# Transposing the rows of x and h by DMA instead of TensorE in a gated cross-attention block

**Trace summary.** One profiled execution on the slowest core, in us unless ns is written; L12 is line 12 of the kernel. 1 busy time (PEld: TensorE's weight loads), 2 busy tenths in 40 slices (PEclk: granted clock), 3 DMA queues, 4 the chain that ended last, 5 costly groups with the idle time before them and its releaser, 6 DMA issues.

```text
span 431.0 us, 9589 instructions
## 1 busy us (share of the span) xinstructions
PE 415.3 (96%) x3561; PEld 324.5 (75%) x3561; DVE 312.1 (72%) x831; ACT 231.9 (54%) x478; POOL 176.2 (41%) x263
## 2 busy tenths in 40 slices
PE   7888999999999999999999999999999999999995
PEld 7786898959885599855997579966897569756952
DVE  4688989889988485845948469475958478585684
ACT  3566589947943258603595047834684047713720
POOL 8524305010562665056620586017420684049170
PEclk9999999999999999999999999999999998999999
DMA  8898130103010113101310004101200022001101
GB/s 276 311 367 227 33 88 4 46 3 111 23 28 27 37 59 76 41 2 43 117 46 7 0 27 135 47 4 55 58 5 5 2 60 75 2 1 45 50 2 54
DMA packets 24252, 28.00 MB, mean 65 GB/s; under 512 B 14888, under 2 KB 15112, under 8 KB 23688
## 3 DMA queue, kind: packets, MB, share of 16 engines
q1 hardware_dynamic: 23768, 21.03, 17.5%
q10 hardware_dynamic: 432, 6.30, 3.8%
HBM read 19.40 MB, written 3.67 MB: 54 GB/s over the span
## 4 chain that ended last, share of the span: by engine, by line
PE 65%; DVE 14%; POOL 8%; ACT 5%; SPq 4%; issue 2%; DMA 2%; DVEq 0%; POOLq 0%; ACTq 0%
PE bank L1612 17%; PE bank L1614 17%; PE bank L1613 17%; SPq L498 3%; PE bank L1591 2%; PE bank L1656 2%; PE bank L1642 2%; PE bank L1623 2%; DVE probs L1133 2%; DVE top L1130 2%; DVE w_slots L1027 2%; POOL w_slots L665 1%; POOL probs L679 1%; POOL w_slots L671 1%; DMA VB<-v_sb 1%
## 5 line engine op out<-in xcount | busy, mean ns | idle before, releaser
L1612 PE MATMUL bank<-hT,w_slots 128*128 128x224 f16 x384 | 100.3, 261 | 0.1
L1613 PE MATMUL bank<-hT,w_slots 128*128 128x224 f16 x384 | 100.2, 261 | 0.0
L1614 PE MATMUL bank<-hT,w_slots 128*128 128x224 f16 x384 | 100.2, 261 | 0.0
L665 POOL TENSOR_TENSOR w_slots<-b_sb,tile_coefs 128x512 f32<-128x512 f32 x39 | 41.1, 1053 | 119.6 <-DMA tile_coefs<-coefs 117.5
L1614 PE MATMUL bank<-w_slots,act 128*128 128x512 f16 x168 | 63.7, 379 | 0.0
L1613 PE MATMUL bank<-w_slots,act 128*128 128x512 f16 x168 | 63.7, 379 | 0.0
L1612 PE MATMUL bank<-w_slots,act 128*128 128x512 f16 x168 | 63.7, 379 | 0.0
L970 ACT ACTIVATE h<-x,ln_r 112x512 f32<-112x512 f32 x16 | 13.0, 814 | 91.1 <-POOL ln_r L709 91.1
L679 POOL TENSOR_TENSOR probs<-probs,sum_rec 112x512 f32<-112x512 f32 x30 | 30.5, 1048 | 48.5 <-DVE sum_rec L1144 48.5
L1166 DVE SCALAR_TENSOR_TENSOR tile_rows<-bank,tile_coefs,tile_rows 128x512 f32<-128x512 f32 x39 | 28.3, 749 | 17.9 <-PE bank L1614 12.9
L1612 PEld LDWEIGHTS bank<-hT,w_slots 128*128 128x128 f16 x384 | 38.9, 101 | 1.0 <-issue 0.3
(11 more groups left out here) (228 smaller groups left out, 975.8 us busy)
## 6 DMA issues: line engine op xcount, KB each, us to landing
w_slots<-w ACTq DMA_DIRECT2D x2, 3072.0 KB, 12.7
x_sb<-x SPq DMA_DIRECT2D x8, 448.0 KB, 3.7
xr<-x SPq DMA_DIRECT2D x8, 448.0 KB, 4.2
out<-tile_rows SPq DMA_DIRECT2D x14, 256.0 KB, 2.0
ctx_sb<-ctx_rows SPq DMA_DIRECT2D x32, 64.0 KB, 3.3
VB<-v_sb SPq DMA_DIRECT2D x128, 4.0 KB, 1.8
w_slots<-wq SPq DMA_DIRECT2D x1, 1024.0 KB, 6.3
w_slots<-wo SPq DMA_DIRECT2D x1, 1024.0 KB, 8.5
```

What stands on the lines that cost most here:

```text
L665: g.tensor_tensor((b2_part if e else b2_sum)[:, u, :], b2_sb[:, e, :], tile_coefs[:, turn.tiles[u] % ROW_TILES, e:e + 1].broadcast_to([P, ...
L1612: t.matmul(dst, left(0), right(0), start=start and i == 0, stop=False)
L1613: t.matmul(dst, left(0), right(1), start=False, stop=False)
L1614: last = t.matmul(dst, left(1), right(0), start=False, stop=stop and i == len(pairs) - 1)
```

**Starting point.**

- median of three runs: 433.2 us (432.02 to 434.89)
- the profiled execution's own time: 432.67 us
- its span in the profile: 431.0 us
- TensorE matmuls busy: 415.3 us, 96%
- VectorE busy: 312.1 us, 72%
- ScalarE busy: 231.9 us, 54%
- GpSimd busy: 176.2 us, 41%
- granted TensorE clock, mean: 0.994 of full speed

**Reference program.**

```python
x = x + tanh(g_xattn) * attention(layernorm(x), ctx, ctx, w_q, w_k, w_v, w_out, mask)
x = x + tanh(g_ffn) * experts(layernorm(x), gate_w, gate_b, w1, b1, w2, b2)

# experts(h): x is (32, 56, 512), three experts of 512 x 512, two of them chosen per sequence
router_input = concatenate([h, mean|h text| / mean|h vision|])      # per token
top_val, top_idx = top_k(softmax(router_input @ gate_w + gate_b), 2)
pre = einsum('bsd,edf->ebsf', h, w1) + b1
act = stack([tanh(pre[0]), gelu(pre[1]), silu(pre[2])])
expert_out = einsum('ebsf,efd->ebsd', act, w2) + b2
```

**Modification.** The normalised rows are rounded and subtracted in token order, straight from SBUF, into x16 and h16 (112 tokens by two halves of 512 fp16 numbers). SyncE then issues one transposing DMA for each half duo, [112, 1024] to [128, 8, 112], into xnT and hT. Only the first duo's xn still goes over TensorE. xn is written over x_sb, so the next load of x waits for the low halves. Queries come behind the first down product in the middle turns. In the last turn the down product 2 comes behind W instead of ahead of it. The last down product of a turn takes bank 4 instead of 7.

```diff
-    [("ctxT", 6, "next"), ("S0", 0, "this"), ("S1", 1, "this"), ("hT0", 4, "prev"), ("hT1", 5, "prev")]
+    [("ctxT", 6, "next"), ("S0", 0, "this"), ("S1", 1, "this")]
...
-    + [("O0", 0, "this"), ("O1", 2, "this"), ("xT0", 1, "next"), ("xT1", 3, "next"), ("vnorm", 4, "next"), ("late", 7, "third")]
+    + [("O0", 0, "this"), ("O1", 2, "this"), ("vnorm", 4, "next"), ("late", 7, "third")]
...
-    + [("W0", 0, "this"), ("W1", 2, "this"), ("dn4", 5, "prev"), ("dn5", 7, "prev"), ("norms_down", 7, "prep")]
+    + [("W0", 0, "this"), ("W1", 2, "this"), ("dn4", 5, "prev"), ("dn5", 4, "prev"), ("norms_down", 7, "prep")]
...
-        xn = sb("xn", [U, 2, DM])
-        xnT = sb("xnT", [P, 2, KC, 2, U], F16)
+        xn = x_sb
+        x16 = sb("x16", [U, 2, 2, DM], F16)
+        xnT = sb("xnT", [P, 2, 2, KC, U], F16)
...
+        abs_junk = sb("abs_junk", [P, 2, DM], BF16)
+        h_abs = abs_junk[0:U]
         h_sum = sb("h_sum", [U, 2])
-        hT = sb("hT", [P, 2, KC, 2, U], F16)
+        h16 = sb("h16", [U, 2, 2, DM], F16)
+        hT = sb("hT", [P, 2, 2, KC, U], F16)
...
                 def load_rows():
-                    sp.wait_ge(xn_ready, 2 * (D + 2))
+                    sp.wait_ge(xT_lo, 2 * (D + 1))
                     carried(sp)
                     sp.dma_start(x_sb[:], x_v[D + 2]).then_inc(x_loaded, 16)
...
                     load_context(D + 2)
-                    if turn.kind != "lead":
-                        load_rows()
+                def turn_next_x():
+
+                    before = turn_of(D - 1)
+                    sp.wait_ge(bank_full[BANK["Q1"]], before.before("Q1") + 1)
+                    carried(sp)
+                    for u in range(2):
+                        sp.wait_ge(xT_lo, 2 * D + u + 1)
+                        carried(sp)
+                        sp.dma_start_transpose(xnT[:, u].rearrange("p s k t -> p (s k) t"),
+                                               x16[:, u].rearrange("p s d -> p (s d)")).then_inc(xT_moved, 16)
+
+                def turn_rows():
+
+                    if turn.prev:
+                        sp.wait_ge(bank_full[BANK["up5"]], turn.before("up5") + 1)
+                        carried(sp)
+                    for u in range(2):
+                        sp.wait_ge(hT_lo, 2 * D + u + 1)
+                        carried(sp)
+                        sp.dma_start_transpose(hT[:, u].rearrange("p s k t -> p (s k) t"),
+                                               h16[:, u].rearrange("p s d -> p (s d)")).then_inc(hT_moved, 16)
+
                 def spread_context_values():
 
                     sp.wait_ge(v_taken, D + 2)
@@ -514,6 +539,9 @@
                     if turn.general:
                         all_windows(sp, D, window)
                     if turn.next:
+                        turn_next_x()
+                        if ahead:
+                            load_rows()
                         spread_context_values()
...
                 if turn.this:
                     sp.wait_ge(ln2_stats, 2 * D + 2)
                     move_rows(True, FIRST_TILE[D - 1] if D else 0)
+                    turn_rows()
...
+                def round_x():
+
+                    if D:
+                        sca.wait_ge(xT_moved, 32 * D)
+                    for u in range(2):
+                        sca.wait_ge(xn_ready, 2 * (D + 1) + u + 1)
+                        a.activation(x16[:, u, 0, :], xn[:, u, :], ACT.Copy, scale=LN_SCALE).then_inc(xT_hi, 1)
+
+                def round_rows(u):
+
+                    if D and u == 0:
+                        sca.wait_ge(hT_moved, 32 * D)
+                    sca.wait_ge(h_ready, 2 * D + u + 1)
+                    a.activation(h16[:, u, 0, :], h[:, u, :], ACT.Copy, scale=LN_SCALE).then_inc(hT_hi, 1)
...
                 def count_rows(N):
 
+                    sca.wait_ge(v_taken, D + 2 if N == D and turn.next else D + 1)
...
-                if turn.prev:
-                    for u in range(2):
-                        full(sca, turn, f"hT{u}")
-                        a.activation(hT[:, 0, :, u, :], bank[BANK[f"hT{u}"]][:, 0:KC * U].rearrange("p (k t) -> p k t", k=KC),
-                                     ACT.Copy, scale=LN_SCALE).then_inc(hT_hi, 1)
...
                     take_probs(3)
                 if turn.next and turn.kind == "mid":
                     normalise(D + 1)
+                    round_x()
...
-                if turn.next and turn.kind != "lead":
-                    turned_x()
...
+                def take_rows(u):
+
+                    sca.wait_ge(ln2_rstd, 2 * D + u + 1)
+                    a.activation(h[:, u, :], x1[:, u, :], ACT.Identity, bias=ln2_r[:, u, 2:3],
+                                 scale=ln2_r[:, u, 1:2]).then_inc(h_ready, 1)
+
+                if turn.kind == "first":
+                    take_rows(0)
+                    round_rows(0)
+                    round_weights(W1 + AHEAD, W1 + 2 * KC, 3)
+                    queries(0)
+                    take_rows(1)
+                    queries(1)
+                    round_rows(1)
+                elif turn.this:
+                    for u in range(2):
+                        take_rows(u)
+                        round_rows(u)
                 if turn.this:
-                    for u in range(2):
-                        sca.wait_ge(ln2_rstd, 2 * D + u + 1)
-                        a.activation(h[:, u, :], x1[:, u, :], ACT.Identity, bias=ln2_r[:, u, 2:3],
-                                     scale=ln2_r[:, u, 1:2]).then_inc(h_ready, 1)
-                    if turn.kind == "first":
-                        round_weights(W1 + AHEAD, W1 + 2 * KC, 3)
-                        queries(0)
-                        queries(1)
                     if turn.kind != "first":
                         count_rows(D)
...
-                def low_rows():
+                def low_x():
 
                     for u in range(2):
-                        free = full(dve, turn, f"hT{u}")
-                        dve.wait_ge(hT_hi, 2 * (D - 1) + u + 1)
-                        v.scalar_tensor_tensor(hT[:, 1, :, u, :],
-                                               bank[BANK[f"hT{u}"]][:, 0:KC * U].rearrange("p (k t) -> p k t", k=KC),
-                                               LN_SCALE, hT[:, 0, :, u, :], ALU.mult, ALU.subtract).then_inc(free, 1)
+                        dve.wait_ge(xT_hi, 2 * (D + 1) + u + 1)
+                        v.scalar_tensor_tensor(x16[:, u, 1, :], xn[:, u, :], LN_SCALE, x16[:, u, 0, :],
+                                               ALU.mult, ALU.subtract).then_inc(xT_lo, 1)
+
+                def low_rows(rows=range(2)):
+
+                    for u in rows:
+                        dve.wait_ge(hT_hi, 2 * D + u + 1)
+                        v.scalar_tensor_tensor(h16[:, u, 1, :], h[:, u, :], LN_SCALE, h16[:, u, 0, :],
+                                               ALU.mult, ALU.subtract).then_inc(hT_lo, 1)
...
+                    low_x()
...
                     down(0)
                     down(1)
-                    down(2)
+                    if turn.kind != "last":
+                        down(2)
...
                 if turn.second:
                     down(0)
                     down(2)
+                    low_rows()
                     gate_up(5)
+                if turn.kind == "last":
+                    down(2)
+                    low_rows((0,))
                 if turn.prev and not turn.second:
                     down(3)
+                    if turn.kind == "last":
+                        low_rows((1,))
                     down(4)
+                    if turn.kind == "mid":
+                        low_rows()
                     if turn.kind != "last":
                         down(5)
...
                     gram_sums(turn, "gram_down", N_W2, NE)
-                    split_weights(W1 + KC, W1 + 2 * KC)
+                    low_rows((0,))
+                    split_weights(W1 + KC, W1 + KC + 2)
...
                         dst = item(f"Q{i}")
-                        taken(pe, turn, "xT0")
-                        taken(pe, turn, "xT1")
+                        if turn.kind == "lead":
+                            taken(pe, turn, "xT0")
+                            taken(pe, turn, "xT1")
+                        else:
+                            pe.wait_ge(xT_moved, 32 * (D + 1))
                         for m in range(2):
                             c = 2 * i + m
                             last = split_chain(dst[:, m * 2 * U:(m + 1) * 2 * U],
                                                [(lambda s, k=k: w_split[:, WQ + k, s, c * P:(c + 1) * P],
-                                                 lambda s, k=k: xnT[:, s, k, :, :].rearrange("p u t -> p (u t)"))
+                                                 lambda s, k=k: xnT[:, :, s, k, :])
                                                 for k in range(KC)])
                         done(f"Q{i}", last)
...
```

(78 more changed lines are left out.)

**After the run.** Change in run time: +2.3%.

The changed kernel takes 443.32 us in the median of four executions (439.78 to 445.40), against 432.63 us for the kernel before, beside which it ran. The ratio is 1.0229, with a 95% interval of 1.0143 to 1.0315: 10.7 us slower, where 421 us was forecast. The profiled execution is the fastest of the four, with 439.78 us and a span of 438.1 us, so the trace explains 7.1 us of difference. The two slowest, at 445 us, had a mean granted clock of 0.976 instead of 0.984.

The account below looks back on a forecast made before the run. The prediction took TensorE to bound the kernel, its matmuls busy for 415.3 of 431.0 us. From 433 us it took 15.3 of transposes and 1 of waiting, added 4 of new waiting: 421 us, range 412 to 440.

Parts of the forecast that it names:

- A middle turn shows no idle time, so what leaves TensorE's queue shortens the kernel: Middle turn of 50.9 us: TensorE never idle, so removed transposes shorten the kernel if the replacement arrives in time.
- the 15.3 us forecast for the kernel: TensorE's queue: 64 transposes of h (8.2 us) and 56 of 64 of xn (7.1 us) taken away.
- A transposing DMA lands as fast as a copy: From sending h to the gate: if transposing costs no more than a plain 448 KB load, 3.7 us, it is hidden.
- 4 us of waiting at the gate: Gate's matmuls, first users of hT: 0.5 us of waiting in each of eight turns, since issues queue on SyncE.
- Rounded and subtracted, about 0.6 us each: Second half of h in a middle turn: ready at 200.75, rounded and subtracted, sent at about 202.0.
- W ahead of a down product pays for the latency: Last turn: W ahead of one down product of 2.6 us roughly pays for the transfer's latency before the tail.

**Why the prediction was wrong.**

The main cause of the slower time: the transposing DMAs of x, and xn's new place in x_sb, hold up other transfers. With the next x loaded early and the tile coefficients issued ahead of half of the small copies, and every transposing DMA left as it was, the kernel took 434.5 us instead of 443.3, 8.8 of the 10.7 us lost (in the spans of the profiled executions 5.9 of 7.1). The second cause keeps it from being faster than before: TensorE's time was the limit in few turns only, and h's longer way to the gate costs more than TensorE gives up. With h back on TensorE, x on DMA and both delays mended, the kernel took 431.8 us, so h's part, with W's new place, adds 2.7 us (3.9 by the ratios to the kernel before, run beside each: 1.0044 and 0.9955), although it relieves TensorE of 8.2 us of transposes.

- **"A middle turn shows no idle time, so what leaves TensorE's queue shortens the kernel": the step that failed.** It was read from one turn and applied to all. Turns 3, 4 and 5 became 1.8, 1.5 and 1.0 us shorter, 4.3 us in all, where about 6 of the 15.3 us forecast for the kernel should have come from. In turns 0 to 2 of the kernel before, VectorE is busy for 90, 87 and 80% of the time, against 66 to 73% in turns 3 to 5. With x alone on DMA (and both delays mended), turn 2 kept its length, 54.78 us against 54.76, with 0.7 us less work on TensorE; that VectorE is what held it is argued, not shown. That kernel took 431.8 us, 0.45% less than the one before, though about 6 us of TensorE's work were gone. With both delays mended in the full change, 434.5 us, 13.5 of the 22.3 us between the forecast of 421 and the 443.3 measured are still there: what this step, the waits below and the clock cost.
- **Side effects on the queues: not in the sum.** They are the other part of the miss, and turned a kernel near the old time into a slower one. SyncE issues in order. The transposes of x, 1.27 us of its queue each in the median and 3.9 us for the two ahead of turn 6, stand ahead of 16 copies that take 10.3 us of it. So coefficients ready at 286.4 were issued at 289.6, and VectorE's waits for them grew from 4.3 to 12.1 us in all. GpSimd's bias sums stand ahead of h's statistics, so h came late, and TensorE waited 4.73 us for the copy of the context behind it. And a load of x that went out 0.7 us later, beside the 3 MB of w1, landed in 11.9 us instead of 4.2. With it early alone, the time was 436.0 us; with the coefficients early alone, 435.8.
- **"A transposing DMA lands as fast as a copy": right for one, a little short for the pair.** Medians are 3.2 us for h and 3.5 for x, for half a duo each, beside 3.7 assumed for both halves. The second goes out about 1.24 us behind the first, so the pair takes some 4.4 us (an estimate, 1.24 and 3.2), 0.7 more than assumed.
- **"4 us of waiting at the gate": right in size, wrong in what it left out.** The gate waited 4.1 us in all. But the 8.3 us for the context's copy, 2.7 for OT and 1.3 for xnT had no term. With h alone on DMA the kernel took 440.2 us, which shows that h's part loses without any help from x.
- **"Rounded and subtracted, about 0.6 us each": right for the rounding, mis-sized for the subtraction.** The rounding took 0.63 us. h's subtraction took 1.36 us in the median, 0.615 before. Lines of the kernel after, the subtraction for h and the same shape for x (ns, min/median/max):

```profile
L1353 DVE SCALAR_TENSOR_TENSOR h<-h x16: 681/1363/1444, 56.0 to 397.0; 112x512 f16<-112x512 f32 x16
...
L1346 DVE SCALAR_TENSOR_TENSOR x<-x_sb,x x14: 674/684/693, 42.4 to 323.0; 112x512 f16<-112x512 f32 x14
```

  The one for x runs while GpSimd mostly rests; that for h mostly runs beside the bias sums. Where GpSimd was idle, h's took 0.68 to 0.69 us too, as in the first two turns. In the kernel before, the first operand came from PSUM. The Trainium skill, page "SBUF — State Buffer", section "Who interferes with whom", says that a VectorE instruction with two SBUF inputs contends with a GpSimd instruction that reads SBUF; the trace agrees, with h's own subtraction at 0.68 us beside an idle GpSimd and 1.36 beside its additions. What this costs the kernel no run shows.
- **"W ahead of a down product pays for the latency": mostly not.** W was now ready to run before OT was, and TensorE waited 1.75 us for it. It began 31.6 us into turn 7 instead of 32.1, not 2.6 us earlier, and the tail's gate still waited 1.6 us for hT. W's place was not undone alone, so whether it gains or loses is open.
- **The clock: not in the sum.** The mean fell from 0.994 to 0.984, which is 7.0 us of full clock missing instead of 2.6 (one minus the clock, times the span), 4.4 us more. It is part of why TensorE was busy for only 7.9 us less, where 15.3 us of transposes had gone. With the waits of turns 6 and 7 and the one ahead of the tail filled by useless matmuls it was 0.996, and the tail, with the same work for TensorE, took 35.5 us instead of 37.2. The Trainium skill, page "TensorE: Matmul & The Clock Gate", section "HAM oscillation — how this bites in real kernels", counts the cost of a throttled stretch as half its length. The tail agrees: its first 11 us show 0.73 and then 0.95 of full clock (5.07 and 6.00 us), which is 1.7 us missing, as a stretch twice as long at half clock would give, and the tail was 1.7 us longer.

What stays open. The two mends gain 7.3 and 7.5 us alone and 8.8 together, more alone than the spans account for (3.5 and 4.5), and the unprofiled executions of the changed kernel, at up to 445 us, have no trace. The early coefficients do more than undo a delay, since VectorE's waits for them end at 1.5 us, below the 4.3 of the kernel before; neither mend was made on that kernel, nor on the one with h alone on DMA, so how much of the 8.8 us is repair and how much a gain of its own is not shown. And the parts do not add up: with h alone on DMA the kernel (440.2 us) is slower than with x and h and both mends (434.5). Of the 7.3 us between their spans (439.5 and 432.2), 4.9 are full clock missing (mean clock 0.976 against 0.987).

**What to carry to other kernels.**

Before moving work from the busiest engine to a DMA, cut the profile by stage and count only the stages in which nothing else is close to full; here three turns of eight paid. Then look at what stands behind the new DMA in its issuing queue and behind the new buffer's release: two transposing DMAs, 3.9 us of queue time, ahead of 16 small copies delayed a few bytes of coefficients by 3 us, and these held up a whole turn. And work whose result is needed at a boundary should not be moved onto a path whose latency is longer than what TensorE has left to do there, since each stop costs its own length and, after some of those here, another 1.7 us of full clock.

**What the runs showed of the hardware.**

- A load of 448 KB issued 0.7 us ahead of a 3 MB load (13.55 and 14.24 us) landed in 3.9 us, and in 3.7 to 5.8 us in four other kernels with the same lead; issued 0.1 us ahead (14.09 and 14.18), in 11.9 us, and in 10.8 and 14.3 us in two others.
- A transposing DMA of 112 x 1024 fp16 numbers holds SyncE's queue for 1.24 us (h) and 1.27 us (x) in the median and up to 2.5, where the plain 448 KB loads into x_sb hold it for 0.34 to 0.52. The 30 of them raised the queue's packets from 23,768 to 51,608, about 930 each, and its share of the 16 engines from 17.5% to 27.6%, for 6.9 MB more. The Trainium skill, page "Advanced Engine Details and Errata", section "X-Bar Transpose (TRN2)", says that transposing DMAs are as fast as regular ones; in landing time nothing here contradicts it (229 KB in 3.2 us, plain loads of 448 KB in 4.0, stores of 256 KB in 2.1), in engine time the trace does: the queue took 1,935 engine-us (27.6% of 16 engines over 438.1 us) instead of 1,207 (17.5% over 431.0), so 728 more for 6.9 MB, nearly twice per byte what it took before (1,207 for 21.0 MB).
- The same subtraction from SBUF took 0.68 us with GpSimd at rest and 1.36 us beside its additions.
- Stops of TensorE of 1.6 us (ahead of the gate of turn 7 and of the tail) were followed by a lower granted clock (0.78 over 356.0 to 361.0, 0.73 over 400.93 to 406.00). One of 1.75 us ahead of W in turn 7 was not (1.00 over 383.61 to 395.00), nor one of 1.71 us in turn 6 of the kernel with both delays mended (1.00 over the turn). The kernel before has such a fall too, behind a stop of only 0.43 us at the gate of turn 7 (0.83 over 352.90 to 362.90), so the length of the stop alone does not decide it.
